# LayerNorm statistics made in the embedding stage, a shorter routing chain and another VectorE order in a four-stage vision and mixture-of-experts kernel

## The diff under test

1. Embedding: after each chunk VectorE makes the rows' mean and variance, GpSimd turns them into shift and scale, and both are stored as two more columns of `seq` (192 to 194). The text rows now pass through SBUF for the same and are stored after the last chunk. Attention's ScalarE reads shift and scale from the loaded rows; LN1's work there goes away on VectorE and GpSimd.
2. Routing: in `choose` the two gate weights are stored unnormalised, and both picks are made by one operation. The last stage normalises the weights with three operations a unit. In `find_rows` TensorE accumulates the sums over the image's two row halves, with two more small matmuls, and VectorE has two linked operations fewer ahead of the rows.
3. VectorE's order in attention: `choose` ahead of `find_rows`, and the split ahead of `normalise(0)`.
4. One identity matrix is made once, in embedding, rather than in each of three stages.

```diff
 embed_patches, VectorE, after the reduction of a chunk:
-                dve.tensor_reduce(emb[i % RING][:, :], ps[i % RING][:, :, :].rearrange("p a c -> p c a"), AXX, ALU.add)\
+                dve.tensor_reduce(emb[i % RING][:, 0:CH], ps[i % RING][:, :, :].rearrange("p a c -> p c a"), AXX, ALU.add)\
                    .then_inc(emb_ev, 1)
+                dve.wait_ge(emb_ev, k * RING + i + 1)
+                spread(turn(k * RING + i), emb[i % RING].rearrange("p (u c) -> p u c", u=1), *one)
+
+            def spread(turn_, of, stats, mv, vare, mr):
+                for u in range(of.shape[1]):
+                    last = dve.bn_stats(stats[:, u, :], of[:, u, 0:CH])
+                last.then_inc(ln_stats, 1)
+                dve.wait_ge(ln_stats, turn_)
+                wait(dve, row_ready, turn_ - 1)
+                dve.memset(carrier[:, :], 0.0)
+                for u in range(of.shape[1]):
+                    last = dve.bn_aggr(mv[:, u, :], stats[:, u, :])
+                last.then_inc(ln_mv, 1)
 embed_patches, GpSimd:
+            def finish(turn_, of, stats, mv, vare, mr):
+                n = of.shape[1]
+                pool.wait_ge(ln_mv, turn_)
+                pool.tensor_tensor(vare[:, :], mv[:, :, 1], eps[:, 0:n], ALU.add).then_inc(ln_var, 1)
+                pool.wait_ge(ln_var, turn_)
+                pool.tensor_tensor(of[:, :, CH + 1], vare[:, :], mhalf[:, 0:n], ALU.pow).then_inc(ln_rstd, 1)
+                pool.wait_ge(ln_rstd, turn_)
+                pool.tensor_tensor(mr[:, :], mv[:, :, 0], of[:, :, CH + 1], ALU.mult).then_inc(ln_mr, 1)
+                pool.wait_ge(ln_mr, turn_)
+                pool.tensor_tensor(of[:, :, CH], mr[:, :], minus[:, 0:n], ALU.mult).then_inc(row_ready, 1)
 embed_patches, SyncE:
             def store(k, i):
                 c, r = k * RING + i, i % RING
-                sp.wait_ge(emb_ev, c + 1)
+                sp.wait_ge(row_ready, turn(c))
...
-                sp.dma_start(seq[:, 128 * gg + 126 - n_txt:128 * gg + 126, :], txt.rearrange("b (u g) c -> g b u c", g=2)[gg, :, :, :])\
-                  .then_inc(rest_out, 16)
+                sp.dma_start(words[B * gg:B * gg + B, :, 0:CH], txt.rearrange("b (u g) c -> g b u c", g=2)[gg, :, :, :]).then_inc(words_in, 16)
...
                 store(rounds - 1, i)
+            sp.wait_ge(row_ready, TXT_AT + 1)
+            for gg in range(2):
+                sp.dma_start(seq[:, 128 * gg + 126 - n_txt:128 * gg + 126, :], words[B * gg:B * gg + B, :, :]).then_inc(rest_out, 16)
 attention_and_routing, TensorE:
                     pe.wait_ge(mask_ready, s - 3)
+                    if not nxt:
+                        pe.wait_ge(summed, s - 4)
                     m = mask2[c % 2][:, :, :].rearrange("p j e -> p (j e)")
-                    pe.matmul(rank_v.rearrange("p j e -> p (j e)"), before[:, :], m, start=True, stop=True)
-                    pe.matmul(total_v.rearrange("p j e -> p (j e)"), ones[:, :], m, start=True, stop=True).then_inc(rk_mm, 1)
+                    pe.matmul(rank_v.rearrange("p j e -> p (j e)"), before[:, :], m, start=True, stop=False)
+                    pe.matmul(rank_v[:, 1, :], ones[:, :], m[:, 0:E], start=False, stop=True)
+                    pe.matmul(total_v, ones[:, :], m[:, 0:E], start=True, stop=False)
+                    pe.matmul(total_v, ones[:, :], m[:, E:2 * E], start=False, stop=True).then_inc(rk_mm, 1)
 attention_and_routing, ScalarE:
-                    act.wait_ge(ln_shift, s + 3)
+                    h_i = h[(c + 2) % 4]
+                    act.wait_ge(h_in[(c + 2) % 4], 16 * (k + (c + 2) // 4 + 1))
...
-                        last = act.activation(xn[:, t, :], h[(c + 2) % 4][:, t, :], ACT.Identity, bias=shift[:, t:t + 1],
-                                              scale=rstd[:, t:t + 1])
+                        last = act.activation(xn[:, t, :], h_i[:, t, 0:CH], ACT.Identity, bias=h_i[:, t, CH:CH + 1],
+                                              scale=h_i[:, t, CH + 1:SEQ])
 attention_and_routing, VectorE, choose:
-                for n in range(2):
-                    last = dve.tensor_tensor(pick[i][:, n, :, :], topi[:, :, n:n + 1].to_broadcast([128, J, E]), eid[:, :, :],
-                                             ALU.is_equal)
-                then(last)
+                then(dve.tensor_tensor(pick[i][:, :, :, :],
+                                       topi[:, :, 0:2].rearrange("p j (n o) -> p n j o", o=1).to_broadcast([128, 2, J, E]),
+                                       over_k(eid[:, :, :]), ALU.is_equal))
...
                 then(dve.tensor_tensor(prod[:, :, :, :], pick[i][:, :, :, :], over_k(sig[:, :, :]), ALU.mult))
-                then(dve.tensor_reduce(chosen[:, :, :], prod[:, :, :, :], AXX, ALU.add))
-                then(dve.tensor_tensor(wsum[:, :], chosen[:, 0, :], chosen[:, 1, :], ALU.add))
-                then(dve.tensor_scalar(wsum[:, :], wsum[:, :], 1e-20, None, ALU.add))
-                then(dve.reciprocal(wsum[:, :], wsum[:, :]))
-                dve.tensor_tensor(x2[c % 4][:, :, ROW:FULL].rearrange("p j n -> p n j"), chosen[:, :, :],
-                                  wsum[:, :].rearrange("p (o j) -> p o j", o=1).to_broadcast([128, 2, J]), ALU.mult)\
+                dve.tensor_reduce(x2[c % 4][:, :, ROW:FULL].rearrange("p j n -> p n j"), prod[:, :, :, :], AXX, ALU.add)\
                    .then_inc(weight_ready, 1)
 attention_and_routing, VectorE, find_rows:
-                then(dve.tensor_tensor(start[i][:, 1, :], start[i][:, 0, :], total_v[:, 0, :], ALU.add))
-                then(dve.tensor_tensor(start[1 - i][:, 0, :], start[i][:, 1, :], total_v[:, 1, :], ALU.add))
-                then(dve.tensor_tensor(rows[:, :, :], rank_v, start[i][:, :, :], ALU.add))
-                then(dve.tensor_tensor(prod2[:, :, :, :], pick[i][:, :, :, :], over_k(rows[:, :, :]), ALU.mult))
-                dve.tensor_reduce(meta[:, :, :], prod2[:, :, :, :], AXX, ALU.add).then_inc(summed, 1)
+                wait(dve, summed, b)
+                dve.tensor_tensor(rows[:, :, :], rank_v, start[i][:, :].rearrange("p (o e) -> p o e", o=1).to_broadcast([128, J, E]), ALU.add)\
+                   .then_inc(place, 1)
+                dve.tensor_tensor(start[1 - i][:, :], start[i][:, :], total_v, ALU.add).then_inc(summed, 1)
+                dve.wait_ge(place, PLACE * b + 1)
+                dve.tensor_tensor(prod2[:, :, :, :], pick[i][:, :, :, :], over_k(rows[:, :, :]), ALU.mult).then_inc(place, 1)
+                dve.wait_ge(place, PLACE * b + 2)
+                dve.tensor_reduce(meta[:, :, :], prod2[:, :, :, :], AXX, ALU.add).then_inc(place, 1)
+                dve.wait_ge(place, PLACE * b + 3)
 attention_and_routing, VectorE, order of a step:
                 if cur:
                     normalise(1)
+                if is_image(k, c - 3):
+                    choose(k, c - 3)
                 if is_image(k, c - 4):
                     find_rows(k, c - 4)
-                if is_image(k, c - 3):
-                    choose(k, c - 3)
-                if cur:
-                    normalise(0)
                 if two:
                     dve.wait_ge(x_high, s + 3)
...
                        .then_inc(x_split, 1)
-                if three:
-                    wait(dve, ln_shift, s + 3)
-                    dve.wait_ge(h_in[(c + 3) % 4], 16 * (k + (c + 3) // 4 + 1))
-                    spread(stats, mv, h[(c + 3) % 4], ln_stats, ln_mv, s + 3)
+                if cur:
+                    normalise(0)
 shared_expert_and_sum, VectorE, at the head of add:
+                dve.wait_ge(y_in[i], 32 * (k + c // 4) + 32)
+                dve.scalar_tensor_tensor(total[:, :], wt[i][:, :, 0], 1e-20, wt[i][:, :, 1], ALU.add, ALU.add).then_inc(weigh, 1)
+                dve.wait_ge(weigh, 3 * u + 1)
+                dve.reciprocal(total[:, :], total[:, :]).then_inc(weigh, 1)
+                dve.wait_ge(weigh, 3 * u + 2)
+                dve.tensor_tensor(wt[i][:, :, :], wt[i][:, :, :], total[:, :].rearrange("p (j o) -> p j o", o=1).to_broadcast([128, J, 2]),
+                                  ALU.mult).then_inc(weigh, 1)
```

More of the change, by code:

```diff
@@ L21 @@
 FULL = ROW + 2
+SEQ = CH + 2
 def wait(eng, sem, value):
@@ L51, in embed_patches @@
     LAG = 8
+    TXT_AT = 2 * RING - 2
+    n_txt = txt.shape[1] // 2
     assert chunks == rounds * RING and m == 128 and seq.shape[0] == B and FIRST < RING
@@ L61, in embed_patches @@
         low = [sb(f"pat_low{i}", [kp, kt, m], F32R) for i in range(RING)]
-        emb = [sb(f"emb{i}", [m, CH]) for i in range(RING)]
-        zpad = sb("zpad", [m, 2, CH])
+        emb = [sb(f"emb{i}", [m, SEQ]) for i in range(RING)]
+        zpad = sb("zpad", [m, 2, SEQ])
+        carrier = sb("carrier_e", [m, 1])
+        words = sb("words", [m, n_txt, SEQ])
+        one = [sb(f"{n}_one", [m, 1, size]) for n, size in (("stats", 6), ("mv", 2))] + [sb(f"{n}_one", [m, 1]) for n in ("vare", "mr")]
```

(73 more changed lines are left out.)

68 lines of the change are left out of this document (23 added, 45 removed).

## The computation

```python
def reference(x, txt, W, Wqkv, Wproj, bproj, w_fc_sh, w_proj_sh, w1, w2, router_w, balance_bias):
    h = einsum('bnf,fd->bnd', patches(x), W)                 # 64 x 196 x 1452 by 1452 x 192
    h = concatenate([h, txt], axis=1)                        # 64 x 228 x 192
    h = h + attn(layernorm(h), Wqkv, Wproj, bproj)           # 12 heads of 16; 4 groups of 55 tokens,
                                                             # 8 auxiliary tokens in every group, averaged after
    x = layernorm(h)
    shared = square(relu(x @ w_fc_sh)) @ w_proj_sh
    scores = sigmoid(x @ router_w.T)                         # 8 experts
    _, idx = top_k(scores + balance_bias, 2)
    tw = take_along_axis(scores, idx, axis=-1)
    tw = tw / (tw.sum(-1, keepdims=True) + 1e-20)
    return h + shared + sum over the two chosen e of tw_e * (square(relu(x @ w1[e].T)) @ w2[e])
```

## Where the time went without the edit

| | before |
|---|---|
| time, median of 3 runs | 1936.75 us (1934.52 to 1949.11) |
| the profiled execution, its own time | 1923.3 us |
| its span | 1921.7 us |
| granted TensorE clock, mean | 0.961 |
| TensorE busy | 1674.0 us, 87% |
| VectorE busy | 1434.3 us, 75% |
| ScalarE busy | 1023.9 us, 53% |
| GpSimd busy | 806.0 us, 42% |
| embedding / attention / experts / last stage begin at about | 0 / 368 / 1290 / 1700 us |

### Its profile

The page is one execution under the profiler, slowest core; times in us unless marked ns, Lnnn a source line. Parts: engine busy times, 40 slices in busy tenths (PEclk is TensorE's granted clock), DMA queues, the critical chain, the costliest instruction groups (busy, mean ns, idle before and its releaser), DMA issues. The chain is left out here.

```text
span 1921.7 us, 51810 instructions
## 1 busy us (share of the span) xinstructions
PE 1674.0 (87%) x17492; PEld 1545.5 (80%) x17492; DVE 1434.3 (75%) x4472; ACT 1023.9 (53%) x1941; POOL 806.0 (42%) x1149
## 2 busy tenths in 40 slices
PE   5999999568888888888888998846999999969998
PEld 5999999557777777777777887736999999958887
DVE  4566666447888888888888888875888888837777
ACT  3354444156666666666666666613555555425454
POOL 0000000114565656666665656563666666641110
PEclk9999999889999999999999899957999999979999
DMA  7777777312222222222222222236777777757896
GB/s 220 242 296 256 252 227 265 93 27 55 72 74 71 73 69 74 69 73 69 74 71 73 72 71 72 67 88 166 218 220 218 220 219 220 219 194 246 290 298 226
DMA packets 176627, 294.07 MB, mean 153 GB/s; under 512 B 44237, under 2 KB 127610, under 8 KB 176460
## 3 DMA queue, kind: packets, MB, share of 16 engines
q1 hardware_dynamic: 137420, 217.64, 38.1%
q0 software_dynamic: 27040, 60.66, 9.8%
q10 hardware_dynamic: 12000, 13.59, 2.1%
HBM read 194.33 MB, written 99.03 MB: 153 GB/s over the span
## 5 line engine op out<-in xcount | busy, mean ns | idle before, releaser
L130 PE MATMUL emb_ps<-w_tok_parts,pat_high 121*128 121x384 f32 x1176 | 338.9, 362 | 25.4 <-DVE pat_low L149 25.3
L947 POOL DMA_INDIRECT y_rows_dram<-y_x,dest_i x244 | 234.3, 960 | 161.8 <-DVE y_x L1020 121.0
L132 PE MATMUL emb_ps<-w_tok_parts,pat_low 121*128 121x192 f32 x1176 | 295.7, 251 | 0.0
L463 POOL DMA_INDIRECT slots_dram<-x,posi x256 | 255.2, 997 | 72.1 <-issue 71.6
L165 ACT ACTIVATE pat_high<-pat 121x1536 fp32r<-121x1536 f32 x98 | 145.9, 1489 | 188.1 <-DMA pat<-patches 179.6
L130 PEld LDWEIGHTS emb_ps<-w_tok_parts,pat_high 121*128 121x128 f32 x1176 | 222.8, 189 | 27.0 <-issue 24.9
L132 PEld LDWEIGHTS emb_ps<-w_tok_parts,pat_low 121*128 121x128 f32 x1176 | 226.3, 192 | 0.0
L149 DVE TENSOR_TENSOR pat_low<-pat,pat_high 121x1536 fp32r<-121x1536 f32 x98 | 171.7, 1752 | 44.4 <-ACT pat_high L165 44.4
L1009 PE MATMUL yp_x<-w_x,hT_x 96*128 96x192 f32 x976 | 178.5, 326 | 0.1
L627 ACT ACTIVATE prob<-prob 128x504 f32<-128x504 f32 (+1 forms) x128 | 106.7, 834 | 117.2 <-DVE prob L794 117.2
L1051 ACT ACTIVATE xT_high_x<-tp_x 96x512 fp32r<-96x512 f32 x122 | 72.6, 595 | 170.8 <-PE tp_x L990 170.8
(11 more groups left out here) (211 smaller groups left out, 4719.4 us busy)
## 6 DMA issues: line engine op xcount, KB each, us to landing
pat<-patches SPq DMA_DIRECT2D x98, 726.0 KB
w_x<-w_experts SPq DMA_DIRECT2D x122, 288.0 KB
x_x<-slots_dram SPq DMA_DIRECT2D x122, 194.0 KB, 2.6
y_c<-y_rows_dram SPq DMA_DIRECT2D x38, 576.0 KB, 6.3
h_sb<-seq_dram SPq DMA_DIRECT2D x64, 192.0 KB, 2.4
x_c<-x_dram POOLq DMA_DIRECT2D x38, 288.0 KB, 6.0
hs_c<-h_dram SPq DMA_DIRECT2D x38, 288.0 KB, 4.2
out_dram<-hs_c ACTq DMA_DIRECT2D x38, 288.0 KB, 3.6
```

Of the source, the lines that this page charges most:

```text
L130: pe.matmul(ps[i][:, :, :].rearrange("p a c -> p (a c)"), high[i][:, t, :], w_parts[:, t, :, :].rearrange("p a c -> p (a c)"), start=(t == ...
L132: last = pe.matmul(ps[i][:, 0, :], low[i][:, t, :], w_parts[:, t, 0, :], start=False, stop=(t == kt - 1))
L463: pool.indirect_dma_start(slots, bass.IndirectOffsetOnAxis(ap=posi[i % 2][:, n, t:t + 1], axis=0), x2[i][:, t, 0:ROW], None).then_inc(sent ...
L947: pool.indirect_dma_start(y_rows, bass.IndirectOffsetOnAxis(ap=dest_i[c % R][:, n:n + 1], axis=0), y[c % R][:, n, :], None).then_inc(y_st[ ...
```

## Forecast, written ahead of the run

Attention was taken as bound by TensorE and VectorE waiting for each other, then by TensorE's busy time. Sum: 1936.75 - 96 (attention) + 9 (embedding) + 2 (last stage) - 4 (attention's start and drain), about 1848 us, range 1818 to 1885.

## Timing with the edit

Change in run time: -5.2%.

| | before | after |
|---|---|---|
| time, median, in the same comparison | 1935.63 us (1931.95 to 1949.11) | 1830.56 us (1825.89 to 1842.19) |
| ratio of the times, with its 95% interval | 1 | 0.9478 (0.9439 to 0.9517) |
| span of the profiled execution | 1921.7 us | 1825.0 us |
| mean granted TensorE clock | 0.961 | 0.965 |
| TensorE busy | 1674.0 us, 87% | 1646.5 us, 90% |

What follows compares the result with a forecast made beforehand.

Steps and rivals of the forecast that it cites:

- VectorE's stream loses 2.0 us an image and could run in 11.5 us: Attention: LN1's statistics (0.83 us), four choose links (0.75) and two finding-rows links (0.38) leave VectorE's order, about 2.0 us an image.
- The routing chain was put at 1.13 us: Attention, VectorE: four of five linked operations go, 0.75 us an image, and two more links in finding rows, 0.38 us.
- The split's place ahead of normalise(0) takes 1.5 of TensorE's 1.97 us of waiting an image: Attention: with the split ahead of the first half's normalisation, most of TensorE's 1.97 us idle goes, taken as 1.5 us an image.
- TensorE's 11.57 us of busy time is a floor, so about 12.0 us an image, 96 us less: Attention: TensorE's busy time, 11.57 us plus 0.1 us for two matmuls, limits an image to about 12.0 us; 96 us less.
- The 4 us that the stage's start and drain were to return: Attention's two ends: its first statistics and shorter drain were to save about 4 us.
- Embedding gives back 9 us: Embedding's end: storing the text rows last costs about 7 us, the last chunk's statistics 2 us.
- the rate of the other chunks holds: Embedding: at most 0.8 us more a chunk brings VectorE to about 300 us, still under TensorE's 340, so no slowdown.
- The last stage's three operations cost 2 us: Last stage: its three extra operations were put at 2 us.
- The slower outcome, TensorE keeping its 13.54 us an image with its waits moved to other releasers: Attention gains nothing and 0.8 us a chunk shows fully in embedding: about 2026 us; chance of slower 0.03.

## Looking back

### Why the prediction was right in its time, and wrong in the order's part and in two of its terms

The kernel went from 1935.63 to 1830.56 us, ratio 0.9478; the forecast was 1848 us in a range of 1818 to 1885. Main cause: VectorE's in-order stream in attention got shorter, by the routing chain and by LN1's statistics, so an image takes 11.65 instead of 13.60 us there. With the shorter chain alone the kernel took 1880.15 us, 0.87 us an image less; LN1's move on top of that, the order still old, took off another 0.88 us (1841.63 us); the new order alone took off nothing (1934.11 us). LN1's move without the shorter chain, and the single identity, were not run by themselves. The runs share the gain out, in us an image; the third column has the length of a step while TensorE's granted clock was 1.00:

| kernel | period | a step at the full clock | ratio |
|---|---|---|---|
| before | 13.60 | 13.60 | 1 |
| new order alone | 13.65 | 13.43 | 1.0028 |
| shorter chain alone | 12.73 | 12.73 | 0.9725 |
| shorter chain and new order, LN1 in attention | 12.13 | 12.13 | 0.9564 |
| shorter chain, LN1 moved, old order | 11.85 | 11.85 | 0.9553 |
| all | 11.65 | 11.65 | 0.9478 |
| all but the shorter find_rows | 12.00 | 12.00 | 0.9591 |
| all but the shorter choose (gate weights normalised there) | 12.70 | 12.35 | 0.9809 |
| all but the shorter chain | 13.83 | 12.89 | 1.0124 |

- *VectorE's stream loses 2.0 us an image and could run in 11.5 us.* The place was right, and 1.95 us came off the period. That the two numbers agree so well is partly luck, as at 11.65 us VectorE is no longer the limit by itself: with 0.61 us of statistics that nobody reads added to each step only 0.21 us showed, and TensorE is busy for 96% of the time. With the old order and the short chain, moving LN1 was worth 12.73 - 11.85 = 0.88 us, where the trace of before had 0.83 us of it. The routing chain was put at 1.13 us; alone it gave 0.87 us. Taken out of the changed kernel it cost 1.24 us in a step at the full clock and 2.18 us in the mean, where the clock fell to 0.91, and the whole gain was gone (1954.67 us).
- *The split's place ahead of normalise(0) takes 1.5 of TensorE's 1.97 us of waiting an image.* The size was right, as TensorE's idle time fell from 1.97 to 0.47 us an image, but this step failed as a cause. The changed kernel with the old order (1841.63 us) has 0.47 us of idle time an image too, and its two waits for VectorE are 0.58 and 0.17 us, against 1.22 and 1.02 us before and 0.37 and 0.44 us with the new order. So the waits went because the stream got shorter. In the kernel before the order by itself did nothing (1.0028). Choose and find_rows changing places delays the release of the score bank, the PSUM bank that holds the ranks and takes the next scores: with the long chain TensorE stood still 0.8 us an image ahead of the scores (30.9 us in 40 images), and its granted clock was 0.93 and 0.91 in the two kernels that have both, against 1.00 in the changed kernel. The order pays once the chain is short: 0.60 us with LN1 still in attention, 0.20 us with LN1 moved.
- *TensorE's 11.57 us of busy time is a floor, so about 12.0 us an image, 96 us less.* Mis-sized: attention became 121.2 us shorter. With the idle time as forecast, the error is the floor: after the change TensorE's busy time is 11.18 us an image, though it has two matmuls more. The busy time of a stretch in which TensorE stops and starts again was taken for the least that it needs. A little of the difference is the clock: from 600 to 1050 us of before, all at the full clock, 378.86 us are 11.45 us an image. The Trainium skill states in Perfetto Trace Analysis, in the note ahead of the section Sequencer Loop, that matmul busy time is a bad measure of how close a kernel is to roofline, as matmuls are pipelined. This trace agrees, with 11.45 against 11.18 us at the same clock. The 4 us that the stage's start and drain were to return did not come: 64 x 1.95 = 125 us against the 121.2.
- *Embedding gives back 9 us.* Mis-sized: 21.5 us. The end was right: from the last reduction to attention's first load 3.6 us became 13.2 us, 9.6 us more. Not seen were the start, 7.0 us later, and the text rows' statistics, which VectorE makes in one block behind the 14th chunk's remainder. At the start the text rows go into SBUF ahead of the patches; the issue of the zero rows' store behind them took 5.91 instead of 2.91 us, the first patch load was issued at 12.43 instead of 9.61 us, and the first nine took 21.25 instead of 16.97 us to issue. With the text rows loaded behind seven chunks TensorE began at 18.91 us. The start of TensorE's first matmul, after:

```profile
29.24 0.66 PE L140 MATMUL emb_ps<-w_tok_parts,pat_high 121*128 121x384 f32 x1 [29.24 <-DVE pat_low L172]
```

against 22.27 us before; and VectorE around the block, after:

```profile
80.31 4.23 DVE L160 BATCH_NORM_STATS2 stats_txt<-words 128x6 f32<-128x192 f32 x16
...
84.67 1.07 DVE L166 BATCH_NORM_AGGREGATE mv_txt<-stats_txt 128x2 f32<-128x6 f32 x15
85.66 1.73 DVE L172 TENSOR_TENSOR pat_low<-pat,pat_high 121x1536 fp32r<-121x1536 f32 x1
...
91.22 0.06 DVE L164 MEMSET carrier_e<- 128x1 f32 x1 [2.98 <-POOL words L203]
```

  The block holds the next chunk's remainder back by 5.4 us, and the next chunk's mean then waits another 2.98 us for GpSimd's part of it. TensorE waits 5.0 us for remainders from 80 to 95 us, and its stretch from its first matmul to its last is 5.0 us longer (342.4 to 347.4). 7.0, 5.0 and 9.6 make up the 21.5 us. Moving the text load and store elsewhere in the stage gained nothing (1833.55 us): TensorE then began at 18.91 us, but the loads blocked the queue for 29.73 us with TensorE already running. The forecast that the rate of the other chunks holds was right: TensorE's matmuls of 100 to 330 us are 1,619 before and after.
- *The last stage's three operations cost 2 us.* They cost nothing that shows: from its first transpose to the end the stage takes 206.8 us before and 206.9 us after. The 3.0 us by which experts and last stage got longer lie in the experts (404.6 to 407.5 us); why was not tried.
- *The slower outcome, TensorE keeping its 13.54 us an image with its waits moved to other releasers.* It did not come, but its first half is what happened with the new order alone: 13.65 us an image, the three waits together 2.10 us against 2.24 us of the two before. With the routing chain left long in the changed kernel it was 13.83 us an image and 1954.67 us.

The two mis-sized terms had opposite signs: the forecast had 25 us too little gained in attention (21 us with the 4 us for its start and drain) and 12.5 us too little lost in embedding. That the time came out 1% from the forecast is in part the luck of these two.

### What to carry to other kernels

Where one engine's in-order stream sets the step, count its links and take them off one by one; reordering is worth trying after that, and only with an eye on which shared buffer each block sets free, as a block moved back moves the release with it. Where a granted clock differs between two runs, compare single steps at the same clock before a difference is put down to the edit's own operations. An engine's busy time in a stretch with gaps is no floor for a stretch without them. Work moved into an earlier stage that has idle time should be looked at where it comes as a block and at the stage's two ends, not as an average share.

### What the runs showed of the hardware

GpSimd's first operation of a chunk's finish, an addition on 128 x 1 elements, took 1302 ns in the mean of 98 in embedding; the same kind of addition, on 128 x 2 elements, took 201 ns in attention before. Timeline of after, one chunk (VectorE, then GpSimd):

```profile
200.55 1.76 DVE L172 TENSOR_TENSOR pat_low<-pat,pat_high 121x1536 fp32r<-121x1536 f32 x1
...
200.65 1.72 POOL L197 TENSOR_TENSOR vare_one<-mv_one,eps 128x1 f32<-128x1 f32 x1 [0.55 <-DVE mv_one L166]
...
202.44 0.54 POOL L199 TENSOR_TENSOR emb<-vare_one,minus_half 128x1 f32<-128x1 f32 x1
```

It starts 0.10 us after VectorE's subtraction of two SBUF tiles and ends 0.06 us after it (202.31 and 202.37). Where no such subtraction runs beside it, behind the last chunks, it takes 0.19 us. The Trainium skill states in SBUF — State Buffer, section SBUF: two separate sides, that VectorE and GpSimd share a port pair as an exclusive lock, which a VectorE operation with two SBUF inputs holds to its end against a GpSimd operation that reads SBUF; the trace agrees, with 1.72 us against 0.19 us. It cost no time here: a chunk takes 3.4 us, and TensorE's matmuls from 100 to 330 us are as many as before.

TensorE's granted clock in attention was 1.00 (2.4 GHz) after the change, and 0.91 and 0.93 in the two kernels with a long chain and the new order. There steps at 1.00 stand beside steps at 0.78 to 0.88, a mix with 1.2 GHz. What TensorE did ahead of that were two waits in each image of some 13 us, 0.8 us for the score bank and up to 1.3 us for normalise(0). With the gate weights' normalisation back in choose, one wait of 1.17 us an image, it was 0.96; the kernel before, with two waits of up to 1.4 and 1.5 us at other places of the step, kept 0.98. What makes the clock fall in the one and not in the other is not shown.

What a lower clock costs differs as much. A step at 0.87 took 13.61 us in the kernel before, against 13.60 us in the mean of its steps at 1.00; with the new order alone 0.88 took 13.85 against 13.43 us, and with the normalisation back in choose 0.87 took 13.59 against 12.35 us.
